# An attention kernel with a decomposed softmax bias: which engine makes the factors of which heads, and where ScalarE's and VectorE's relation steps stand in a tile

## The edit

The heads whose factors GpSimd makes become 1, 4, 7, 10 and 13 (five for four), so VectorE makes eleven. VectorE's factors of heads 0 and 1 came from SBUF and are now gone or read ps_p as the others do, which puts the factor of the next tile's head 0 behind the copy to ps_p, at the end of the tile. GpSimd makes head 1 of the next tile ahead of time. The copy of a tile's gate columns (cur) moves from VectorE to ScalarE, two tiles ahead. ScalarE's relation exponentials, reciprocal passes, the ps_p copy, the xnT copy and TensorE's query and key projections stand at other heads; GpSimd's order changes with them. In the parts not shown nothing else differs.

```diff
     NROW = 8
-    POOL_HEADS = (4, 8, 12, 15)
+    POOL_HEADS = (1, 4, 7, 10, 13)
     DVE_HEADS = tuple(h for h in range(H) if h not in POOL_HEADS)
     NPH, NDH = len(POOL_HEADS), len(DVE_HEADS)
-    FROM_PSUM = 2
     LAG = 2
...
             if step == 0:
-                wait(dve, kap_ok, t + 1)
-                wait(dve, a12_ok, t + 1)
+                wait(dve, cur_ok, t + 1)
                 wait(dve, p_ok, 2 * t)
-                wait(dve, s_ok, H * (t - 1))
-                nc.vector.tensor_scalar(cur[k][:].unsqueeze(1), small[:, bass.ds(t % (2 * NT), 1), :],
-                                        1.0, None, ALU.mult).then_inc(cur_ok, 1)
-                dve.wait_ge(cur_ok, t + 1)
                 wait(dve, pm_free, 4 * (NT * (t // NT) + NT) - 1)
...
             if h == 0:
-                wait(dve, p_ok, 2 * t + 2)
-            elif h == FROM_PSUM:
                 wait(dve, pc_ok, t + 1)
-            p1 = R[k][1] if h < FROM_PSUM else ps_p
             wait(dve, t_ok, 2 * (H * t + h) + 2)
-            nc.vector.scalar_tensor_tensor(r[:], p1[:], rho[:, h:h + 1], R[k][0][:],
+            nc.vector.scalar_tensor_tensor(r[:], ps_p[:], rho[:, h:h + 1], R[k][0][:],
                                            ALU.mult, ALU.add).then_inc(fd_ok, 1)
...
             act.sem_inc(pm_free, 1)
+
+        def act_cur(act, t, k):
+            wait(act, kap_ok, t + 1)
+            wait(act, a12_ok, t + 1)
+            nc.scalar.copy(cur[k][:].unsqueeze(1), small[:, bass.ds(t % (2 * NT), 1), :]).then_inc(cur_ok, 1)
 
...
                 pool_p(pool, 0, 0, 1)
+                pool_f(pool, 0, 0, 1)
 
...
                 pool_f(pool, t, k, 4)
-                if followed(t, pro):
-                    pool_rem(pool, t - 1 + AHEAD)
                 for n in range(2 * look):
...
                 if followed(t, pro):
-                    pool_lo(pool, t - 1 + AHEAD)
-                pool_f(pool, t, k, 8)
+                    pool_rem(pool, t - 1 + AHEAD)
+                pool_f(pool, t, k, 7)
                 for n in range(2 * look):
                     pool_sum(pool, t + 1, 1 - k, n)
+                if followed(t, pro):
+                    pool_lo(pool, t - 1 + AHEAD)
                 if post:
                     pool_xrb(pool, t - 1)
-                pool_f(pool, t, k, 12)
+                pool_f(pool, t, k, 10)
                 if pro:
...
                     pool_t(pool, t + 1)
+                pool_f(pool, t, k, 13)
                 for n in range(2 * look):
...
                     pool_gT(pool, t + AHEAD)
-                pool_f(pool, t, k, 15)
+                if look:
+                    pool_f(pool, t + 1, 1 - k, 1)
                 if pro:
...
                         dve_f(dve, t, k, u + 1)
-                    elif look:
-                        dve_f(dve, t + 1, 1 - k, 0)
                     dve_s(dve, t, k, u)
...
                         dve_qk(dve, t + AHEAD)
+                    if look and u == 15:
+                        dve_f(dve, t + 1, 1 - k, 0)
 
...
                 front(act, NT)
+                for t in range(2):
+                    act_cur(act, t, t)
                 for step in range(3):
...
                         act_aT(act, t - 2)
-                    if look and u in (1, 4, 5):
-                        act_rel(act, t + 1, 1 - k, (1, 4, 5).index(u))
-                    if followed(t, pro) and u == 3:
+                    if look and u in (1, 3, 4):
+                        act_rel(act, t + 1, 1 - k, (1, 3, 4).index(u))
+                    if followed(t, pro) and u == 4:
                         act_mid(act, t - 1 + AHEAD)
...
                         act_gate(act, t + NT, 1 - par, ib)
-                    if pro and u == 8:
+                    if pro and u == 9:
                         act_xT(act, t + AHEAD)
-                    if look and u == 9:
+                    if look and u == 8:
                         act_y0(act, t + 1)
...
                         act_d(act, t + AHEAD)
-                    if look and u == 15:
+                    if look and u == 14:
                         act_p(act, t + 1, 1 - k)
+                    if u == 15 and not (isinstance(t, int) and t >= TILES - 2):
+                        act_cur(act, t + 2, k)
 
...
                         pe_g(pe)
-                    if pro and u in (12, 13):
-                        pe_qk_proj(pe, p, om_next, u - 12)
+                    if pro and u in (13, 14):
+                        pe_qk_proj(pe, p, om_next, u - 13)
                     if post and u == 15:
```

## The computation

```python
q, k, v = (x @ Wq.T + bq), (x @ Wk.T + bk), (x @ Wv.T + bv)      # split into 16 heads of 16
attn_scores = jnp.einsum('bihd,bjhd->bhij', q, k) / scale
logits = li[:, :, None, :] + lj[:, None, :, :] + rel_b           # li, lj = x @ rel_W halves, 3 relations
relation_probs = jax.nn.softmax(logits, axis=-1)
bias = jnp.einsum('bijk,hk->bhij', relation_probs, logical_bias)
gate = jax.nn.sigmoid(x @ gate_W.T + gate_b)
attn_scores = attn_scores + gate * bias
attn_weights = jax.nn.softmax(attn_scores, axis=-1)
out = jnp.einsum('bhij,bjhd->bihd', attn_weights, v) @ Wo.T + bo
```

## Baseline

| | before |
|---|---|
| median of 3 runs | 7135.28 us (7127.81 to 7138.75) |
| profiled execution, its own time | 7135.68 us |
| its span | 7133.4 us |
| granted TensorE clock, mean | 0.904 |
| PE / DVE / ACT / POOL busy over the span | 76% / 72% / 54% / 57% |

### One profiled run, no edit

The page is one execution under the profiler, slowest core; times in us unless marked ns, Lnnn a source line. Parts: engine busy times, 40 slices in busy tenths (PEclk is TensorE's granted clock), DMA queues, the critical chain, the costliest instruction groups (busy, mean ns, idle before and its releaser), DMA issues. The chain is left out here.

```text
span 7133.4 us, 118280 instructions
## 1 busy us (share of the span) xinstructions
PE 5442.6 (76%) x36898; PEld 3381.9 (47%) x36898; DVE 5159.8 (72%) x6459; ACT 3841.4 (54%) x5466; POOL 4031.8 (57%) x2175
## 2 busy tenths in 40 slices
PE   4688888888887888877545667677667676999999
PEld 3466665656665656655432222222222223666665
DVE  1788888888888888788776988988988985121221
ACT  1788888888888888888413344344344342111111
POOL 2777777767777777766322866866866864000000
PEclk7899999999999999999767888888888888999999
DMA  1212121111212121110123443443443443101110
GB/s 37 35 28 39 28 40 28 34 30 26 41 26 42 26 40 27 24 36 16 51 95 107 156 139 119 156 142 122 150 145 125 144 139 132 44 29 44 29 44 9
DMA packets 402205, 486.08 MB, mean 68 GB/s; under 512 B 226464, under 2 KB 304032, under 8 KB 401712
## 3 DMA queue, kind: packets, MB, share of 16 engines
q1 hardware_dynamic: 401712, 479.68, 23.2%
HBM read 394.25 MB, written 85.33 MB: 67 GB/s over the span
## 5 line engine op out<-in xcount | busy, mean ns | idle before, releaser
L1409 PE MATMUL c_ps_y<-c_hc,c_ident 128*128 128x512 f32 x2048 | 1108.4, 690 | 640.6 <-POOL c_hc L1435 313.2
L326 DVE CUSTOM_DVE_ANT_0 srow<-srow,ps_s,cur 128x1024 f32<-128x1024 f32 x1024 | 1304.1, 1274 | 331.8 <-PE ps_s L469 284.4
L1428 POOL TENSOR_TENSOR c_db<-c_conv,c_bs 128x1024 f32<-128x1024 f32 x512 | 1199.3, 2368 | 447.7 <-DVE c_conv L1569 347.7
L398 ACT ACTIVATE srow<-srow,nmax 128x1024 f32<-128x1024 f32 x1024 | 1186.1, 1158 | 272.9 <-DVE nmax L326 255.4
L407 ACT COPY AT<-ps_t 128x512 f32<-128x512 f32 x2048 | 1109.1, 593 | 258.1 <-PE ps_t L480 256.5
L480 PE MATMUL ps_t<-ident,srow 128*128 128x128 f32 x8192 | 1139.1, 284 | 17.6 <-ACT AT L407 16.8
L1463 ACT ACTIVATE c_pd<-c_dt,c_a_neg 128x1024 f32<-128x1024 f32 x512 | 571.6, 1117 | 1075.2 <-DVE c_hc L1595 948.6
L480 PEld LDWEIGHTS ps_t<-ident,srow 128*128 128x128 f32 x8192 | 1003.3, 147 | 278.8 <-ACT AT L407 68.3
L469 PE MATMUL ps_s<-K,Q 96*128 96x512 bf16 x2048 | 646.1, 398 | 600.0 <-DVE nmax L326 506.6
L1409 PEld LDWEIGHTS c_ps_y<-c_hc,c_ident 128*128 128x128 f32 x2048 | 421.9, 217 | 1324.5 <-issue 632.6
L1586 DVE TENSOR_TENSOR_SCAN c_pd<-c_pd,c_db 128x1024 f32<-128x1024 f32 x384 | 877.2, 2284 | 38.4 <-ACT c_pd L1463 35.7
(11 more groups left out here) (182 smaller groups left out, 8100.3 us busy)
## 6 DMA issues: line engine op xcount, KB each, us to landing
c_bs<-bc_rows_d SPq DMA_DIRECT2D x256, 512.0 KB, 4.8
c_cs<-bc_rows_d SPq DMA_DIRECT2D x256, 512.0 KB, 4.0
parts_d<-parts SPq DMA_DIRECT2D x65, 384.0 KB, 3.3
K<-parts_d SPq DMA_DIRECT2D x192, 128.0 KB, 4.6
Q<-parts_d SPq DMA_DIRECT2D x384, 64.0 KB, 2.9
ym_d<-c_conv SPq DMA_DIRECT2D x32, 512.0 KB, 2.9
d_ym<-ym_d SPq DMA_DIRECT2D x16, 1024.0 KB, 7.2
xt<-in_x SPq DMA_DIRECT2D x65, 128.0 KB, 3.3
```

The source lines that it names most:

```text
L326: nc.vector.tensor_tensor_reduce(r[:], r[:], ps_s[:], cur[k][:, h:h + 1], BIG, ALU.add, ALU.min, nmax[:, h % NROW:h % NROW + 1]).then_inc( ...
L398: nc.scalar.activation(r[:], r[:], ACT.Exp, scale=-1.0, bias=nmax[:, h % NROW:h % NROW + 1]).then_inc(e_ok, 1)
L1409: last = nc.tensor.matmul(ps_y[:, c, cut], ident[:], hc[(2 * n + c) % RING][:, cut], start=n == 0, stop=n == NS - 1)
L1428: nc.gpsimd.tensor_tensor(db[(2 * n + c) % RING][:], conv[:, 2 * pair + c, :], bs[n % RING][:], ALU.mult).then_inc(db_ok, 1)
```

## Forecast, written ahead of the run

It took the handshake over the single score buffer and engines' fixed orders as the bound; 1.3, 0.9 and 0.5 us made 2.7 us a tile, 173 us over 64 tiles, 7135 to 6962 us, range 6880 to 7080.

## Measured

Change in run time: -1.6%.

The kernel after takes 7018.59 us in the median (7013.93 to 7021.66), the kernel before 7135.44 us. The ratio is 0.9837, with a 95% interval of 0.9820 to 0.9854: 117 us faster, where 173 us were forecast. The profiled execution has a span of 7012.1 us and a mean granted clock of 0.914 (0.904 before).

A forecast was written before the change was run, and what follows sets the result against it.

The forecast's parts named there:

- No engine filled the tile, and the waits set its length: Attention's steady stretch: tiles take 51.3 us, the busiest engine 42.9; the score-buffer handshake and fixed orders set the period.
- 1.3 us of VectorE's 3.4 us less would reach the end: VectorE's work per attention tile falls 3.4 us, to 39.3; roughly 1.3 us of it shortens the tile.
- 0.9 us of the reciprocal wait: VectorE's 1.8 us a tile waiting for GpSimd's product: relation chain one head earlier removes about half, 0.9 us.
- 0.5 us of the score wait: VectorE's waits for scores, 4.9 us a tile over the single score buffer, were to shrink by 0.5 us.
- Projections one head later relieve TensorE, under 1 us: TensorE's projections one head later ease a crowded stretch of TensorE, taken to be worth under 1 us.
- The way to the other side: Tile's end: GpSimd's order becomes the chain, VectorE's head-0 factor waits; 3.64 us lost against 2.7 won, about 7195 us; slower 0.07.

## Looking back

### Why the prediction was right in its direction and range, and wrong in most terms of its sum

**The main cause.** The kernel became 117 us faster (7135.4 to 7018.6 us) because ScalarE's reciprocal passes of the relation chain stand at head 8 and no longer at head 9, with the sums that they read ready in time. In the kernel before the passes began 30.3 us after the read of head 0, and the product that GpSimd makes from them was done 1.7 us after VectorE had come to its reciprocal step. In the kernel before with ScalarE's relation steps and GpSimd's two steps on the parts moved, and nothing else, the passes began 27.6 us after the read of head 0, the wait was gone, the stretch from head 11's score read to head 12's fell from 5.36 to 3.54 us, and the kernel took 7027.9 us; the four GpSimd heads, the SBUF reads and the cur copy were all as before. What the rest of the change won on top (139 us) was spent again on one step, the xnT copy a head later (130 us). Without the new order on GpSimd the same relation steps made the kernel slower, 7177.6 us: the middle part's copy, now a head later, held GpSimd up, the sums were done 29.6 us after the read of head 0, and the passes had to wait for them. GpSimd's 133.6 us of waiting for the parts in 1000 us of the kernel before were not what made the chain late, as its sums were done 3.9 us ahead of the passes in each of 20 tiles. That the passes' own place is what counted is read from these times; whether the passes alone, a head earlier, would have given the gain with GpSimd's order as it was is open; no run has it.

**No engine filled the tile, and the waits set its length.** Right: VectorE, ScalarE and TensorE were each busy some 42 to 43 us of 51.3 in the kernel before, and the largest moves of the time came from steps put elsewhere: GpSimd's two steps on the parts alone made 150 us (7177.6 to 7027.9 us).

**1.3 us of VectorE's 3.4 us less would reach the end.** Wrong as a term that stands by itself. With fewer and PSUM-only factors, cur on ScalarE and GpSimd's new order, but all of ScalarE's and the projections' places as before, the kernel took 7182.5 us, 45 us slower than the kernel before. The head-0 factor now waits for the copy of the probabilities to PSUM, ps_p: 48.5 us in 1000 us there, and with this copy alone put back at head 15 the kernel after took 7116.6 us, 98 us more. With the chain in time the other part does count: the kernel with all of the change but the xnT copy's new place took 6889.0 us, 139 us less than the 7027.9 us with the chain alone, where the two SBUF factors had grown to 2.96 us each beside GpSimd's passes. Giving head 1 back to VectorE, 1.28 us of work a tile, cost 16 us in all, 0.25 us a tile. VectorE's busy time also fell less than worked out, 2.3 us a tile: its first logit step went from 753 to 1085 ns and the reciprocal step from 1225 to 1612 ns. GpSimd's rose to 38.8 us and not to 40.3, as its adding passes took 2383 ns for 2518.

**0.9 us of the reciprocal wait.** The mechanism, a chain one head earlier, was right, and the size was off: with ScalarE's relation steps and GpSimd's two steps on the parts moved and nothing else (7027.9 us) all of the wait went, 1.8 us a tile after head 11, where half was forecast. TensorE had also paused for 2.76 us behind this wait, and in one tile of the kernel before (2036 to 2045 us) its granted clock was at 0.50 some 1.4 us later: eight projection matmuls took 2.07 us instead of 1.16. With the wait gone the matmuls are fast in every tile, but this brought nothing on balance: after head 13 the stretch fell from 3.88 to 2.93 us, and after heads 14 and 15 it grew by 1.4 us together, as the two SBUF factors then began within GpSimd's passes in every tile.

**0.5 us of the score wait.** Wrong. VectorE's waits at its score reads grew from 5.2 to 6.9 us a tile (101.4 and 138.0 us in 1000 us). With the xnT copy back at head 8 they are 3.7 us (77.3 us), so it is this copy that turned them.

**Projections one head later relieve TensorE, under 1 us.** They relieved nothing. In the kernel before this step alone gave 7133.5 us, a ratio of 0.9994 with an interval of 0.9984 to 1.0003. The slow stretch after head 13 came, in 10 of 19 tiles, behind the pause two heads earlier, and in all tiles it is back at 2.93 us when that pause shrinks to 0.86 us, with the projections where they were.

**What the sum left out.** ScalarE's copy of xnT one head later. It was listed with the places that moved and was given no price, although TensorE needs it at head 9. TensorE waits for it 2.27 us in each tile, its matmuls behind the wait run slow in 9 of 20 tiles, and the stretch after head 10 grows from 2.71 to 5.61 us. With the copy back at head 8 the kernel takes 6889.0 us, 130 us less. A smaller one: at head 6 VectorE's factor of head 8 now stands behind the wait for V's matmul (24.4 us in 20 tiles against 12.8), and that stretch grew by 1.7 us; no run changed this alone.

**How it adds up.** The forecast of 2.7 us a tile met 1.8 (117 us over 64 tiles). Gains of 4.6 us at heads 11 to 14, where both the chain and the two SBUF factors that are gone have a part, of 0.8 us at heads 0 and 1 and of 1.1 us at heads 5, 7 and 8 stand against 2.9 and 1.7 us lost at heads 10 and 6. That the time lay within the range, 6880 to 7080 us, owes much to these errors cancelling.

**The way to the other side**, GpSimd's order at the tile's end becoming the chain (7195 us), did not come about. GpSimd's two last multiplications were done in time (at 2042.8 us, in the tile whose head-0 factor VectorE starts at 2047.9 us). The other thing that this rival named, the ps_p copy, was close: it ended 0.2 us ahead of that factor, and with the copy one head later each tile's end takes 2.1 us more (6.39 us for 4.28 from head 15 to the next head 0).

In TensorE's clock the trace agrees with the Trainium skill: the section "What's actually happening" of "TensorE: Matmul & The Clock Gate" has the array's clock at 1.2 GHz by default and released to 2.4 GHz by activity. Here the granted clock was 0.50 in 2041 to 2043 us of the kernel before and 0.57 in 2032 to 2034 us of the kernel after, each behind a pause of TensorE of 2.3 to 2.8 us, and 0.99 or 1.00 in the windows ahead of it.

### What to carry to other kernels

Where engines meet in a fixed order, price every step that the change moves, the small ones too: ask when its input is there, who stands behind it in the same queue, and what the reader does meanwhile. A long wait in a table of waits is not yet a cost: compare the time at which the waiting engine's result is ready with the time at which it is read (here 3.9 us to spare beside 133.6 us of waiting). A step that is moved can use up such spare time and turn a harmless wait into a costly one. Here the relation steps moved alone made the kernel slower (7177.6 us), and with GpSimd's order moved along they gave the gain (7027.9 us). A slow stretch of TensorE should be traced back to the pause ahead of it before it is put down to the work in it, and what it costs should be read over the whole tile, as here the steps behind it got shorter where it was there.

### What the runs showed of the hardware that was not expected

A pause of 2.27 us on TensorE was followed at once by a granted clock of 0.57 and 0.58 for 4 us, in which eight 128x128 matmuls took 2.08 us instead of 1.16; a pause of 2.76 us in the kernel before was followed by 1.4 us at 0.99 and then 0.50. The same pause does not always do it: of 20 tiles of the kernel after with the 2.27 us pause, 11 have these matmuls at 1.16 us.

VectorE's steps on SBUF got slower where a pass of GpSimd was running when they began. Its factor with both inputs from SBUF had taken 1272 to 3025 ns before, and 2827 to 3194 ns in the run that moved the relation steps and GpSimd's order alone; with one input from PSUM it took 1270 to 1283 ns before, and this is the form of all that are left in the kernel after (1184 to 1284). The reciprocal step, with two SBUF inputs, went from 1225 to 1612 ns, and the first logit step, with one, from 753 to 1085 ns. The two engines took turns: in the kernel before a factor from SBUF that began 0.44 us into a GpSimd pass of 2.37 us took 3.01 us, which is the rest of that pass and 1.1 us more (at 1992.92 us); one that began 0.15 us ahead of the pass took 1.27 us, and the GpSimd pass took 3.36 us instead of 2.40 (at 2050.17 us). Durations of the factors in the kernel before (least, median and most, in ns):

```profile
L315 DVE SCALAR_TENSOR_TENSOR srow<-ps_p,rho,R x196: 1270/1277/1283, 1499.8 to 2492.3; 128x1024 f32<-128x1024 f32 x196
L315 DVE SCALAR_TENSOR_TENSOR srow<-R,rho,R x38: 1272/1448/3025, 1534.2 to 2462.5; 128x1024 f32<-128x1024 f32 x38
```

The Trainium skill, "GPSIMD Engine Reference", section "Key points", says that GpSimd shares its SBUF interfaces with VectorE and contends with instructions that have two SBUF inputs or run in a two-port mode. The spread of the SBUF factors and the steady time of the PSUM ones agree with it.
